# Word part of the pooled tables added by VectorE instead of TensorE, pool rows in fp32, in an eight-core transformer block

## Chip, cores and metric

One Trainium2 chip, all 8 cores; each core runs the same program on its own 4 of the 32 sequences and shares nothing with the others. The metric is the device time of the slowest core in microseconds (us), median of several executions.

## What is computed

The reference is a tokenizer ("tower") followed by a linear attention block and a mixture-of-experts block. Only the tower matters here:

```
h     = emb[chunks] + pos                      # 64 words, 8 positions per chunk, width 128
local = h + mlp2(ln(h))                        # lw1, gelu, lw2
summ  = local.mean(over the 8 positions) @ pool_w + pool_b
hmsg  = summ
3 rounds: messages from the 4 chunks before and the chunk itself, mlp2, mean,
          update mlp2, hmsg = ln(hmsg + upd)
logits = ln(local + hmsg @ bc_w + bc_b) @ head_w
h = logits; h += attention(ln(h)); h += experts(ln(h))
```

`local` depends only on the word (64) and the position (8), so the kernel makes it as a table of 512 rows, and the sum over a chunk is a product with a one-hot matrix.

## The kernel before, in words

All engines are programmed by hand in five queues (SyncE issues DMAs; TensorE, ScalarE, VectorE and GpSimd compute), each strictly in the order written, with named semaphores between them. There is no planner.

The opening has these steps. SyncE loads `words`, `small` (identity, biases, constants), the first part of `towerw` (semaphore `ld_mlp`), the ids, the rest of `towerw` (`ld_tow`) and `consts` (`ld_cst`), L333 to L341. VectorE adds word and position rows into `htab` (L1039: 4 tiles of 128 table rows), takes their statistics, GpSimd the reciprocal roots (L1398), VectorE the normalised rows `xt` (L1058). TensorE meanwhile multiplies `htab` by the identity (L377), which leaves its columns in the two banks of `local_bank`, where the second layer of the MLP later adds itself (`local_layer`, L433, `start=False`); VectorE copies them to `hcols` (L1052). TensorE runs filler products on a zero tile (`keep_warm`, L366), transposes `xt` (L385), and forms the folded weight lw2 @ pool_w and a bias column (L390, L391). ScalarE applies the gain and bias of the norm to the transposes (`lnT`, L818). TensorE then runs the first layer (L395) and, between its halves, hcols @ pool_w (L401); ScalarE takes the GELU `g1` (L823); TensorE adds g1 @ w2p (L407), and `pool_mm` is signalled. ScalarE copies the pooled table out as fp16 high part (`top_p`, L827), VectorE forms the low part (`table_p`, L1086), TensorE forms five small weight products (L414 to L419) and then multiplies both parts by the fp16 one-hot (L426). ScalarE reads three small products (L831 to L833), adds the bias, and makes `hT` (L836); `h_ready` starts the first round.

In each of three rounds TensorE multiplies `hT` by the message weights (L466 to L476), ScalarE and VectorE make five lagged GELUs (L866 to L869, L1110), TensorE sums them (L489), VectorE scales (L1112), ScalarE takes another GELU (L875), TensorE closes the row (L499), ScalarE squares it (L880), GpSimd takes the root (L1398), VectorE scales (L1120), and TensorE transposes back (L509). Other work sits in the gaps: in the first round `local_layer` (L433), `bx_table` (L441) and `local_copy` on ScalarE (L841), in the second `local_table` (L448), the fp16 splits of weights on ScalarE (L859, L873) and the two-part table for the logits (`local_top`, `local_rest`). SyncE issues the loads for attention and experts once `pool_mm` is 1 (L344). GpSimd, after its roots, adds `m1_both` (L1412), waits for the one-hot, clears `mT` and expands `pick` over the memory of the ids (L1416, L1417), then makes `hcount` in each round (L1425). Attention and experts follow and take the time from about 41 us on.

Of the kernel before, what the change touches and what calls it, by code (L numbers as in the profile page):

```python
# [20 lines left out]
F16 = mybir.dt.float16  # L21
# [28 lines left out]
def position(t):  # L50
# [21 lines left out]
T_L1, T_PW, T_L2T, T_L2, T_MA, T_MB, T_M2T, T_UA, T_UB, T_U2T, T_BCT, T_HW, T_END = (  # L72
    0, 256, 384, 640, 896, 1024, 1152, 1280, 1408, 1536, 1664, 1792, 1856)
# [28 lines left out]
def build(nc, ids, words, small, consts, towerw, attnw, w1, w2, out):  # L102
    with ExitStack() as ctx:
# [45 lines left out]
        hcols = sb("hcols", [P, 4, P])  # L149
# [5 lines left out]
        top_p = sb("top_p", [P, POS // 2, DT], F16)  # L155
        table_p = sb("table_p", [P, POS // 2, DT], F16)
# [205 lines left out]
        def _(pe):  # L362
# [11 lines left out]
            pe.wait_ge(s("ld_small"), 16)  # L374
            pe.wait_ge(s("htab_ready"), 2)
            for k in range(4):
                i = mm(PS[:, local_bank(k // 2), k % 2 * P:(k % 2 + 1) * P], htab[:, k, :], ident, start=k % 2 == 0, stop=False)  # L377
                if k % 2 == 1:
                    i.then_inc(s("hcol_mm"), 1)
            keep_warm(6, 4, 512, True)  # L380

            for k2 in range(2):
                for k in (2 * k2, 2 * k2 + 1):
                    pe.wait_ge(s("xt_ready"), k + 1)
                    nc.tensor.transpose(PS[:, 4 * k2, k % 2 * P:(k % 2 + 1) * P], xt[:, k, :], ident).then_inc(s("xtT"), 1)  # L385
                keep_warm(6, 2, 256, True)

            pe.wait_ge(s("ld_mlp"), 16)
            for f in range(2):
                mm(PS[:, B_FOLD, f * P:(f + 1) * P], tw[:, T_L2T + f * P:T_L2T + (f + 1) * P], tw[:, T_PW:T_PW + P])  # L390
            mm(PS[:, B_FOLD, 256:257], tw[:, T_PW:T_PW + P], tb[:, B_L2:B_L2 + 1]).then_inc(s("w2p_mm"), 1)  # L391
            for k in range(2):
                pe.wait_ge(s("lnT_ready"), k + 1)
                for f in range(2):
                    mm(PS[:, mlp_bank(f, k), 0:256], tw[:, T_L1 + f * P:T_L1 + (f + 1) * P], lnT[:, k * 256:(k + 1) * 256]  # L395
                       ).then_inc(s("mlp1"), 1)
                if k == 1:
                    pe.wait_ge(s("w2p_ready"), 2)
                pe.wait_ge(s("hcols_ready"), k + 1)
                for c in (2 * k, 2 * k + 1):  # L400
                    mm(PS[:, pool_bank(k), c % 2 * P:(c % 2 + 1) * P], hcols[:, c, :], tw[:, T_PW:T_PW + P],  # L401
                       start=c % 2 == 0, stop=False)
            for k2 in range(2):
                for f in range(2):
                    pe.wait_ge(s("g1_ready"), 2 * k2 + f + 1)
                    for k in (2 * k2, 2 * k2 + 1):
                        i = mm(PS[:, pool_bank(k2), k % 2 * P:(k % 2 + 1) * P], g1[:, f, k * P:(k + 1) * P], w2p[:, f, :],  # L407
                               start=False, stop=f == 1)
                i.then_inc(s("pool_mm"), 1)


# [3 lines left out]
            mm(PS[:, B_SMALL, 384:384 + P], tw[:, T_U2T:T_U2T + P], center)  # L415
            mm(PS[:, B_SMALL, 192:193], tw[:, T_UB:T_UB + P], tb[:, B_M2:B_M2 + 1])
            pe.wait_ge(s("gh_ready"), 1)
            mm(PS[:, B_SMALL, 0:D], center, gh[:, :])
            mm(PS[:, B_SMALL, 64:64 + D], fb_bc[:, :], tw[:, T_HW:T_HW + D]).then_inc(s("small_mm"), 1)  # L419

            pe.wait_ge(s("onehot_ready"), 1)
            for k2 in range(2):
                for table, ready in ((top_p, s("top_p_ready")), (table_p, s("table_p_ready"))):
                    pe.wait_ge(ready, k2 + 1)
                    for k in (2 * k2, 2 * k2 + 1):
                        i = mm(PS[:, B_SELF, 256:256 + NCHUNK], table[:, k, :], onehot[:, k, :],  # L426
                               start=k == 0 and table is top_p, stop=k == 3 and table is table_p)
            i.then_inc(s("summ"), 1)

            def local_layer(k2):  # L430

                for f in range(2):
                    i = mm(PS[:, local_bank(k2), 0:256], tw[:, T_L2 + f * P:T_L2 + (f + 1) * P],  # L433
                           g1[:, f, k2 * 256:(k2 + 1) * 256], start=False, stop=f == 1)
# [29 lines left out]
            for r in range(ROUNDS):  # L464
# [14 lines left out]
                if r == 0:  # L479
                    pe.wait_ge(s("small_read"), 3)  # L480
# [12 lines left out]
                elif r == 0:  # L493
                    local_layer(0)
# [3 lines left out]
                pe.wait_ge(s("t_gu"), r + 1)  # L498
                mm(PS[:, B_ROW, 0:DT], gu[:, :], u2c[:, :], start=False).then_inc(s("t_r"), 1)  # L499
# [297 lines left out]
        def _(act):  # L797
# [18 lines left out]
            for k in range(2):  # L816
                act.wait_ge(s("xtT"), 2 * k + 2)
                a(lnT[:, k * 256:(k + 1) * 256], PS[:, 4 * k, 0:256], bias=tb[:, B_LB:B_LB + 1],  # L818
                  scale=tb[:, B_LG:B_LG + 1]).then_inc(s("lnT_ready"), 1)
            for k in range(2):  # L820
# [4 lines left out]
            for k in range(2):  # L825
                act.wait_ge(s("pool_mm"), k + 1)
                a(top_p[:, 2 * k:2 * k + 2, :], PS[:, pool_bank(k), 0:256].rearrange("p (c n) -> p c n", c=2), ACT.Copy, scale=ST  # L827
                  ).then_inc(s("top_p_ready"), 1)
            a(take_high[:, :], ident, ACT.Copy, scale=sm[:, S_COL + 2:S_COL + 3]).then_inc(s("take_high_ready"), 1)
            act.wait_ge(s("small_mm"), 1)  # L830
            a(w2u[:, :], PS[:, B_SMALL, 256:256 + P]).then_inc(s("small_read"), 1)  # L831
            a(u2c[:, :], PS[:, B_SMALL, 384:384 + P]).then_inc(s("small_read"), 1)
            a(updb1_all[:, :], PS[:, B_SMALL, 192:193], bias=tb[:, B_U1:B_U1 + 1]).then_inc(s("small_read"), 1)  # L833
            act.wait_ge(s("w2p_ready"), 2)
            act.wait_ge(s("summ"), 1)
            a(hT[:, :], PS[:, B_SELF, 256:256 + NCHUNK], bias=pbias[:, :], scale=1.0 / (POS * ST)  # L836
              ).then_inc(s("h_ready"), 1)
            a(rt[:, DT:TAB], PS[:, B_SMALL, 0:D]).then_inc(s("rt_ready"), 1)
            a(hb[:, :], PS[:, B_SMALL, 64:64 + D]).then_inc(s("small_read"), 1)

            def local_copy(k):  # L841
                act.wait_ge(s("locb_ready"), 1)
                act.wait_ge(s("mlp2"), k + 1)
                a(local[:, 2 * k:2 * k + 2, :], PS[:, local_bank(k), 0:256].rearrange("p (c n) -> p c n", c=2),
                  bias=locb2[:, 0:1], scale=ST).then_inc(s("local_ready"), 1)
# [15 lines left out]
            act.wait_ge(s("small_read"), 3)  # L861
            for r in range(ROUNDS):
# [19 lines left out]
                if r == 0:  # L882
                    local_copy(1)
# [116 lines left out]
        def _(dve):  # L1000
# [49 lines left out]
            def hcols_copy(k2):  # L1050
                dve.wait_ge(s("hcol_mm"), k2 + 1)
                v.tensor_copy(hcols[:, 2 * k2:2 * k2 + 2, :], PS[:, local_bank(k2), 0:256].rearrange("p (c n) -> p c n", c=2)  # L1052
                              ).then_inc(s("hcols_ready"), 1)

            hcols_copy(0)
# [27 lines left out]

            for k in range(2):
                dve.wait_ge(s("top_p_ready"), k + 1)
                v.scalar_tensor_tensor(table_p[:, 2 * k:2 * k + 2, :],  # L1086
                                       PS[:, pool_bank(k), 0:256].rearrange("p (c n) -> p c n", c=2), ST,
                                       top_p[:, 2 * k:2 * k + 2, :], ALU.mult, ALU.subtract).then_inc(s("table_p_ready"), 1)

            def local_rest(pair):  # L1090
                dve.wait_ge(s("top_l_ready"), pair + 1)
                tt(table_l[:, 2 * pair:2 * pair + 2, :],
                   PS[:, loc_bank(pair), 0:2 * TAB].rearrange("p (c n) -> p c n", c=2),
                   top_l[:, 2 * pair:2 * pair + 2, :], ALU.subtract).then_inc(s("table_l_ready"), 1)
# [9 lines left out]
            for r in range(ROUNDS):  # L1104
# [4 lines left out]
                for d in range(1, LAGS):  # L1109
# [3 lines left out]
                   PS[:, B_AGG, 0:NCHUNK].rearrange("p (b n) -> p b n", b=NB), inv, ALU.mult).then_inc(s("t_upre"), 1)  # L1113
                if r == 2:
# [10 lines left out]
                if r == 0:  # L1125
                    dve.wait_ge(s("decay_raw"), 1)
# [258 lines left out]
        def _(pool):  # L1385
# [24 lines left out]

            pool.wait_ge(s("ld_tow"), 16)
# [3 lines left out]
            pool.wait_ge(s("onehot_ready"), 1)  # L1415
# [124 lines left out]
def laid_out(inputs):  # L1540
# [35 lines left out]
    def every(row):  # L1576
# [12 lines left out]
        "towerw": np.concatenate([t["lw1"], t["pool_w"], t["lw2"].T, tiles(t["lw2"], 2), tiles(t["msg_w1"], 2),  # L1589
# [26 lines left out]
```

## Time and profile before

| | us |
|---|---|
| runs before (3) | 119.98, 120.29, 118.93; median 119.98 |
| the profiled execution | 120.21 |
| span of its slowest core (core 5), first to last instruction | 118.7 |
| spans of its cores 0 to 7 | 117.7, 116.8, 116.0, 115.7, 117.1, 118.7, 117.2, 116.1 |
| mean granted clock of its cores 0 to 7, as a share of full | 0.986, 0.985, 1.000, 1.000, 0.985, 0.986, 0.985, 1.000 |
| busy on core 5: TensorE, VectorE, ScalarE, GpSimd | 106.6, 67.2, 66.2, 41.2 |

Times inside the span are counted from core 5's first instruction unless another core is named. The profiled execution took 1.5 us more than the span of its slowest core. Matmul records overlap, so start-to-start distances tell TensorE's pace, not the length of a record. An fp32 product shows as two matmul records.

### The profile page before, as it was taken

How to read it: one execution, taken by the hardware profiler on the slowest of the kernel's cores; microseconds unless marked ns; L12 is line 12 of the kernel's file. 1: busy time of each engine (PE TensorE's matmuls, PEld its weight loads, DVE VectorE, ACT ScalarE, POOL GpSimd, SP SyncE). 2: the span in 40 equal slices, each digit the busy share in tenths (PEclk: the TensorE clock that was granted, in tenths of full speed). 3: DMA queues.
4: the chain of work that ended last, by engine and by line, in shares of the span. 5: the costliest groups of instructions: out<-in, count | busy, mean ns of one | idle time of the engine just before them, and what ended most of it. 6: DMA issues, size and time to landing. Idle time of an engine off the chain costs nothing.

```text
span 118.7 us, 2806 instructions; the slowest of 8 cores (115.7 to 118.7 us)
## 1 busy us (share of the span) xinstructions
PE 106.6 (90%) x841; PEld 59.7 (50%) x841; DVE 67.2 (57%) x204; ACT 66.2 (56%) x160; POOL 41.2 (35%) x56
## 2 busy tenths in 40 slices
PE   3689997999899898999994999997999999899992
PEld 1177997779687643445552452543344232243371
DVE  1471522053255539899857479961865599365341
ACT  5099647549463593485175577415677756457500
POOL 7351521030110167388504004700480298007500
PEclk9999999999999999999999599999999999999999
DMA  1993019993000000000000000000000000000011
GB/s 28 263 270 139 0 8 240 210 182 101 0 6 0 0 0 0 6 3 3 6 3 0 0 0 6 0 0 0 6 3 0 0 0 0 6 0 3 0 44 44
DMA packets 1774, 4.68 MB, mean 39 GB/s; under 512 B 224, under 2 KB 736, under 8 KB 1632
## 3 DMA queue, kind: packets, MB, share of 16 engines
q1 hardware_dynamic: 1760, 4.51, 15.2%
q8 instruction: 7, 0.11, 0.4%
q14 instruction: 7, 0.06, 0.2%
HBM read 4.24 MB, written 0.26 MB: 38 GB/s over the span
## 4 chain that ended last, share of the span: by engine, by line
PE 67%; DVE 10%; issue 7%; POOL 5%; ACT 4%; DMA 4%; DVEq 0%; SPq 0%; ACTq 0%; POOLq 0%
PE PS L364 63%; DMA sm<-in_small 4%; POOL rstd_f L1398 2%; ACT hT L799 2%; DVE mtok L1261 1%; DVE rw L1258 1%; PE PS L638 1%; ACT square L799 1%; POOL rstd_a L1398 1%; DVE rw L1256 1%; POOL rstd_u L1398 1%; PE PS L526 1%; PE PS L509 1%; DVE rmax L1252 1%; POOL rstd_c L1398 1%
## 5 line engine op out<-in xcount | busy, mean ns | idle before, releaser
L799 ACT ACTIVATE gring<-PS,sm 128x512 f32<-128x512 f32 x36 | 22.9, 682 | 12.8 <-PE PS L364 12.8
L364 PE MATMUL PS<-gring,w_sb 128*64 128x512 f32 x72 | 19.4, 616 | 0.5 <-DVE yacc L1284 0.5
L364 PE MATMUL PS<-idle 128*128 128x128 f16 (+2 forms) x111 | 17.6, 304 | 1.9 <-DVE idle L1036 1.9
L364 PE MATMUL PS<-xs,w_hi 128*128 128x512 f16 x36 | 14.3, 396 | 0.0
L364 PE MATMUL PS<-xs,w_lo 128*128 128x512 f16 x36 | 14.1, 393 | 0.0
L364 PEld LDWEIGHTS PS<-idle 128*128 128x128 f16 x111 | 9.2, 105 | 7.2 <-issue 4.4
L364 PEld LDWEIGHTS PS<-xs,w_hi 128*128 128x128 f16 x36 | 3.5, 98 | 12.2 <-issue 9.9
L1197 DVE TENSOR_TENSOR probs<-PS,decay 128x512 f32<-128x512 f32 x12 | 7.7, 680 | 2.1 <-PE PS L364 2.1
L1444 POOL TENSOR_TENSOR probs<-probs,decay 128x512 f32<-128x512 f32 x4 | 5.1, 1271 | 9.9 <-ACT probs L799 9.8
L1398 POOL TENSOR_TENSOR rstd_c<-ve_c,minus_half 128x2 f32<-128x2 f32 x4 | 2.8, 706 | 12.0 <-DVE ve_c L1028 12.0
L1459 POOL TENSOR_TENSOR yacc<-yacc,ytmp 128x512 f32<-128x512 f32 x3 | 3.8, 1269 | 8.4 <-DVE ytmp L1293 8.4
L1398 POOL TENSOR_TENSOR rstd_u<-ve_u,minus_half 128x1 f32<-128x1 f32 x3 | 1.7, 554 | 14.3 <-ACT square L799 14.3
L364 PEld LDWEIGHTS PS<-gring,w_sb 128*64 128x64 f32 x72 | 3.7, 134 | 4.2 <-issue 3.1
L799 ACT ACTIVATE square<-PS,eps_col 128x128 f32<-128x128 f32 x11 | 3.9, 375 | 2.7 <-PE PS L364 2.5
L799 ACT ACTIVATE qk_hi<-PS 128x512 f16<-128x512 f32 x8 | 4.2, 599 | 2.1 <-PE PS L364 2.0
L364 PE MATMUL PS<-probs,vx 128*32 128x128 f32 x128 | 5.4, 279 | 0.0
L799 ACT ACTIVATE xs<-PS 64x256 f16<-64x256 f32 (+1 forms) x6 | 2.7, 446 | 4.5 <-PE PS L638 2.3
L1110 DVE TENSOR_TENSOR pre<-PS,a_sb 128x128 f32<-128x128 f32 x12 | 2.7, 283 | 4.3 <-ACT a_sb L799 4.3
L799 ACT ACTIVATE o<-PS 64x256 f32<-64x256 f32 x4 | 1.5, 378 | 6.3 <-PE PS L364 6.3
L1272 DVE COPY mb<-PS 128x512 f32<-128x512 f32 x4 | 2.7, 689 | 4.0 <-PE PS L364 4.0
L364 PEld LDWEIGHTS PS<-xs,w_lo 128*128 128x128 f16 x36 | 3.6, 99 | 2.1
L364 PE MATMUL PS<-pre,w2u 128*128 128x128 f32 (+4 forms) x30 | 4.5, 290 | 0.0
(203 smaller groups left out, 231.2 us busy)
## 6 DMA issues: line engine op xcount, KB each, us to landing
w_raw<-in_w SPq DMA_DIRECT2D x2, 576.0 KB, 9.7
tw<-in_towerw SPq DMA_DIRECT2D x1, 608.0 KB, 7.0
w_sb<-in_w SPq DMA_DIRECT2D x1, 576.0 KB, 11.7
wa<-in_attnw SPq DMA_DIRECT2D x1, 388.0 KB, 6.4
words_sb<-in_words SPq DMA_DIRECT2D x1, 320.0 KB, 3.5
tw<-in_towerw SPq DMA_DIRECT2D x1, 320.0 KB, 6.5
cst<-in_consts SPq DMA_DIRECT2D x1, 272.0 KB, 7.1
ids_sb<-in_ids SPq DMA_DIRECT2D x2, 128.0 KB, 5.6
```

The costliest lines, as they stand in the source:

```text
L364: return nc.tensor.matmul(o, lhsT, rhs, start=start, stop=stop, skip_group_check=True)
L509: nc.tensor.transpose(PS[:, B_TRN, 0:NCHUNK], rtok[:, :], ident).then_inc(s("t_T"), 1)
L526: i = nc.tensor.transpose(PS[0:D, t1_bank(h, c2), c2 * P:(c2 + 1) * P], xn[:, h, c2, :], ident)
L638: i = nc.tensor.transpose(PS[0:D, t2_bank(h, c2), c2 * P:(c2 + 1) * P], xn2[:, h, c2, :], ident)
L799: return nc.scalar.activation(o, i, f, **kw)
L1110: tt(pre[:, d, :], PS[:, B_NBR, N0 - d:N0 - d + NCHUNK], a_sb[:, :], ALU.add).then_inc(s("t_pre"), 1)
L1197: tt(probs[:, b, j, :].rearrange("p (a g c) -> p a g c", a=2, g=2), PS[:, score_bank(h, n), :].rearrange("p (a g c) -> p a g c", a=2, g=2) ...
L1252: ch.step(v.tensor_scalar(rmax[:, h, 3, :], rmax[:, h, 2, :], 1.0, None, ALU.add))
L1272: v.tensor_copy(mb[:, h, pr, :], PS[:, weight_bank(h, pr), :]).then_inc(s(f"m_loaded{h}{pr}"), 1)
L1398: g.tensor_tensor(rstd[key][:, cols], ve[key][:, cols], minus_half[:, cols], ALU.pow).then_inc(s("rstd_" + key), 1)
L1444: g.tensor_tensor(p, p, decay[:, 2 * j:2 * j + 2, :].rearrange("p (o g) c -> p o g c", o=1) .broadcast_to([P, 2, 2, CH]), ALU.mult).then_i ...
L1459: g.tensor_tensor(yacc[:, h, :], yacc[:, h, :], yraw(pr) if h == 0 else ytmp[:, pr % 2, :], ALU.add).then_inc(s("y_sum"), 1)
```

## The change

- The first layer's input: VectorE makes `lnT` from the transposes, not ScalarE. The products with the identity and hcols @ pool_w are gone. Fillers: 6 of 512 columns ahead of the transposes, none between.
- Pooled table: TensorE makes emb @ pool_w once (`wpw`, 128 columns), VectorE adds it to the g1 @ w2p result while it copies that to an fp32 `table32`. The position part goes into the bias as a mean (`posum`, reduced on VectorE, one product of one column, `pbias`). The product with the one-hot is in fp32, with a second, fp32 one-hot. `top_p` and `table_p` are gone.
- Local columns: GpSimd adds transposed words and positions (`htabT`); VectorE (not ScalarE) adds them and the bias to the second layer (`local_copy`). The factor ST moves to `local_top` and `local_rest`.
- Order: the one-hot product stands ahead of the small weight products; two of these (`head_tables`) move into the first round, with their two copies on ScalarE; `u2c` is copied behind the first round's GELUs.
- The first part of `towerw` grows by 136 columns (320 KB to 388 KB).

```diff
@@ tensor
-            for k in range(4):
-                i = mm(PS[:, local_bank(k // 2), k % 2 * P:(k % 2 + 1) * P], htab[:, k, :], ident, start=k % 2 == 0, stop=False)
-            keep_warm(6, 4, 512, True)
-            for k2 in range(2):
-                for k in (2 * k2, 2 * k2 + 1):
-                    pe.wait_ge(s("xt_ready"), k + 1)
-                    nc.tensor.transpose(...)
-                keep_warm(6, 2, 256, True)
+            keep_warm(6, 6, 512, True)
+            transposes(0)
             pe.wait_ge(s("ld_mlp"), 16)
             for f in range(2):
-                mm(PS[:, B_FOLD, f * P:(f + 1) * P], ...)
-            mm(PS[:, B_FOLD, 256:257], tw[:, T_PW:T_PW + P], tb[:, B_L2:B_L2 + 1]).then_inc(s("w2p_mm"), 1)
+                i = mm(PS[:, B_FOLD, f * P:(f + 1) * P], ...)
+            i.then_inc(s("w2p_mm"), 1)
+            mm(PS[:, 6, 256:256 + DT], tw[:, T_WT:T_WT + P], tw[:, T_PW:T_PW + P]).then_inc(s("wpw_mm"), 1)
+            transposes(1)
             for k in range(2):
                 pe.wait_ge(s("lnT_ready"), k + 1)
                 for f in range(2):
                     mm(PS[:, mlp_bank(f, k), 0:256], ...).then_inc(s("mlp1"), 1)
-                if k == 1:
-                    pe.wait_ge(s("w2p_ready"), 2)
-                pe.wait_ge(s("hcols_ready"), k + 1)
-                for c in (2 * k, 2 * k + 1):
-                    mm(PS[:, pool_bank(k), c % 2 * P:(c % 2 + 1) * P], hcols[:, c, :], tw[:, T_PW:T_PW + P], ...)
+            pe.wait_ge(s("posum_ready"), 1)
+            mm(PS[:, 1, 256:257], tw[:, T_PW:T_PW + P], posum[:, 1:2]).then_inc(s("pbias_mm"), 1)
+            pe.wait_ge(s("w2p_ready"), 1)
+            pe.wait_ge(s("wpw_ready"), 1)
             ...
+            pe.wait_ge(s("onehot_ready"), 1)
+            for k2 in range(2):
+                pe.wait_ge(s("table_ready"), k2 + 1)
+                for k in (2 * k2, 2 * k2 + 1):
+                    i = mm(PS[:, B_SELF, 256:256 + NCHUNK], table32[:, k, :], onehot32[:, k, :], start=k == 0, stop=k == 3)
+            i.then_inc(s("summ"), 1)
             pe.wait_ge(s("ld_tow"), 16)
             pe.wait_ge(s("ld_cst"), 16)
             ...
-            pe.wait_ge(s("onehot_ready"), 1)
-            for k2 in range(2):
-                for table, ready in ((top_p, s("top_p_ready")), (table_p, s("table_p_ready"))):
-                    ...
+            def head_tables():
+                pe.wait_ge(s("small_read"), 3)
+                pe.wait_ge(s("gh_ready"), 1)
+                mm(PS[:, B_SMALL, 0:D], center, gh[:, :])
+                mm(PS[:, B_SMALL, 64:64 + D], fb_bc[:, :], tw[:, T_HW:T_HW + D]).then_inc(s("small_mm"), 1)
             ...
                 elif r == 0:
+                    head_tables()
                     local_layer(0)
@@ scalar
-            for k in range(2):
-                act.wait_ge(s("xtT"), 2 * k + 2)
-                a(lnT[:, k * 256:(k + 1) * 256], PS[:, 4 * k, 0:256], ...).then_inc(s("lnT_ready"), 1)
             ...
-                a(top_p[:, 2 * k:2 * k + 2, :], ...).then_inc(s("top_p_ready"), 1)
+            act.wait_ge(s("pbias_mm"), 1)
+            a(pbias[:, :], PS[:, 1, 256:257], bias=tb[:, B_PB:B_PB + 1]).then_inc(s("pbias_ready"), 1)
             a(take_high[:, :], ...)
+            act.wait_ge(s("summ"), 1)
+            a(hT[:, :], PS[:, B_SELF, 256:256 + NCHUNK], bias=pbias[:, :], scale=1.0 / POS).then_inc(s("h_ready"), 1)
             act.wait_ge(s("small_mm"), 1)
             a(w2u[:, :], ...)
-            a(u2c[:, :], ...)
             a(updb1_all[:, :], ...)
             ...
+                if r == 0:
+                    a(u2c[:, :], PS[:, B_SMALL, 384:384 + P]).then_inc(s("small_read"), 1)
+                    act.wait_ge(s("small_read"), 2)
                 act.wait_ge(s("t_upre"), r + 1)
                 a(gu[:, :], upre[:, :], ACT.Gelu, bias=updb1_all[:, :]).then_inc(s("t_gu"), 1)
                 if r == 0:
-                    local_copy(0)
+                    head_copies()
@@ vector
-            hcols_copy(0)
             for k in range(4):
                 ...
-            hcols_copy(1)
+            normal_copy(0)
             dve.wait_ge(s("w2p_mm"), 1)
             v.tensor_copy(w2p[:, :, :], ...)
+            normal_copy(1)
+            dve.wait_ge(s("wpw_mm"), 1)
+            v.tensor_copy(wpw[:, :], PS[:, 6, 256:256 + DT]).then_inc(s("wpw_ready"), 1)
+            ch.step(v.tensor_reduce(posum[:, 0:1], tw[:, T_POS:T_POS + POS], op=ALU.add, axis=AX_X))
+            ch.settle()
+            v.tensor_scalar(posum[:, 1:2], posum[:, 0:1], 1.0 / POS, tb[:, B_L2:B_L2 + 1], ALU.mult, ALU.add)
             ...
+            v.tensor_scalar(onehot32[:, :, :], ids_sb[:, 0:POS // 2, :], ..., ALU.is_equal).then_inc(s("onehot_ready"), 1)
             v.tensor_scalar(onehot[:, :, :], ...).then_inc(s("onehot_ready"), 1)
             ...
-                v.scalar_tensor_tensor(table_p[:, 2 * k:2 * k + 2, :], ...)
+                dve.wait_ge(s("pool_mm"), k + 1)
+                tt(table32[:, 2 * k:2 * k + 2, :], PS[:, pool_bank(k), 0:256]..., wpw[:, :]..., ALU.add).then_inc(s("table_ready"), 1)
+            def local_copy(k):
+                dve.wait_ge(s("locb_ready"), 1)
+                dve.wait_ge(s("htabT_ready"), 2)
+                dve.wait_ge(s("mlp2"), k + 1)
+                v.scalar_tensor_tensor(local[:, 2 * k:2 * k + 2, :], PS[...], locb2[:, 0:1], htabT[...], ALU.add, ALU.add)
             ...
+                if r == 0:
+                    local_copy(0)      # behind upre
             ...
+                    local_copy(1)      # behind rtok, ahead of decay
@@ gpsimd, behind the two roots
+            pool.wait_ge(s("ld_mlp"), 16)
+            for o in range(2):
+                g.tensor_tensor(htabT[:, :, o, :], tw[:, T_WT:...]..., tw[:, T_POS + 4 * o:...]..., ALU.add).then_inc(s("htabT_ready"), 1)
-            pool.wait_ge(s("onehot_ready"), 1)
+            pool.wait_ge(s("onehot_ready"), 2)
```

## Rows read from the trace of the kernel before

**Rows 1.** Spans of two cores, with the mean granted clock.
```profile
core 5: 118.7 us, clock 0.986
core 6: 117.2 us, clock 0.985
```

**Rows 2.** The chain that ended last, in time: start, length, what.
```profile
18.04 0.39 ACT hT L799
```

**Rows 3.** Timeline of TensorE, core 5, 6 to 18: start, length, what.
```profile
6.31 2.05 PE L364 MATMUL PS<-sm,htab 128*128 128x128 f32 x8 [1.29 <-DMA sm<-in_small]
...
8.15 1.91 PE L364 MATMUL PS<-idle 128*128 128x512 f16 x4
...
9.86 0.63 PE L385 MATMUL PS<-sm,xt 128*128 128x128 f32 x2
...
11.17 0.61 PE L364 MATMUL PS<-tw 128*128 128x128 f32 x4
...
11.76 1.11 PE L364 MATMUL PS<-lnT,tw 128*128 128x256 f32 x4
...
14.46 1.95 PE L364 MATMUL PS<-w2p,g 128*128 128x128 f32 x16
...
17.64 0.28 PE L364 MATMUL PS<-onehot,table_p 128*128 128x128 f16 x2
```

**Rows 4.** Timeline of VectorE and ScalarE, core 5, 12 to 16.
```profile
12.00 0.42 DVE L1063 COPY w2p<-PS 128x256 f32<-128x256 f32 x1 [2.61 <-PE PS L364]
...
12.53 0.48 DVE L1069 TENSOR_SCALAR onehot<-ids_sb,sm 128x512 f16<-128x512 int32 x1
12.54 0.91 ACT L799 ACTIVATE g<-PS,sm 128x256 f32<-128x256 f32 x2 [0.76 <-PE PS L364]
...
13.72 0.06 DVE L1082 MEMSET PS<- 128x4 f32 x1
...
15.61 0.38 ACT L799 ACTIVATE top_p<-PS 128x256 f16<-128x256 f32 x1 [0.86 <-PE PS L364]
```

**Rows 5.** GpSimd, core 5: one group of its lines, one timeline row.
```profile
L1431 POOL TENSOR_TENSOR h_pb<-h_res,sm 128x256 f32<-128x256 f32 x2 | 1.5, 732 | 0.0
...
13.61 1.88 POOL L1417 CAST ids_sb<-cst 128x2048 f16<-128x2048 f32 x1
```

**Rows 6.** Timeline of core 5 in the first and the second round.
```profile
21.53 1.04 PE L364 MATMUL PS<-g,tw 128*128 128x256 f32 x4
...
22.73 0.46 PE L364 MATMUL PS<-u2c,gu 128*128 128x128 f32 x2 [0.16 <-ACT gu L799]
...
28.28 0.51 ACT L799 ACTIVATE w_hi<-w_raw 128x384 f16<-128x384 f32 x1
```

**Rows 7.** DMA: the issue; landing on core 5, on core 1 (us); traffic in 40 slices.
```profile
1.95 0.42 SPq L335 DMA_DIRECT2D tw<-in_towerw  x1
...
tw<-in_towerw SPq DMA_DIRECT2D x1, 320.0 KB, 6.5
...
tw<-in_towerw SPq DMA_DIRECT2D x1, 320.0 KB, 7.1
...
GB/s 28 263 270 139 0 8 240 210 182 101 0 6 0 0 0 0 6 3 3 6 3 0 0 0 6 0 0 0 6 3 0 0 0 0 6 0 3 0 44 44
```

**Rows 8.** Timelines of core 6 (three rows), core 1 and core 3.
```profile
6.58 1.03 PE L364 MATMUL PS<-idle 128*128 128x512 f16 x4
...
8.14 0.56 PE L385 MATMUL PS<-sm,xt 128*128 128x128 f32 x2 [0.54 <-DVE xt L1058]
...
12.79 0.39 PE L364 MATMUL PS<-w2p,g 128*128 128x128 f32 x2
...
12.63 0.61 PE L364 MATMUL PS<-w2p,g 128*128 128x128 f32 x4
...
10.65 0.70 DVE L1069 TENSOR_SCALAR onehot<-ids_sb,sm 128x512 f16<-128x512 int32 x1
```

**Rows 9.** One stretch of core 5: busy by engine, granted clock, DMA.
```profile
66.00:67.00 1.00, 1.00 (x5) 0.37 (x4) 0.79 (x2) 0.25 (x1) 0.00 (x0) 0.50 0.00 0
```

More of the change, by code:

```diff
@@ L148, in build @@
         g1 = sb("g1", [P, 2, 4 * P])
-        hcols = sb("hcols", [P, 4, P])
+        htabT = sb("htabT", [P, 4, 2, VOCAB])
+        wpw = sb("wpw", [P, DT])
+        posum = sb("posum", [P, 2])
+        onehot32 = sb("onehot32", [P, POS // 2, NCHUNK])
+        table32 = sb("table32", [P, POS // 2, DT])
         w2p = sb("w2p", [P, 2, DT])
@@ L407, in _ @@
                         i = mm(PS[:, pool_bank(k2), k % 2 * P:(k % 2 + 1) * P], g1[:, f, k * P:(k + 1) * P], w2p[:, f, :],
-                               start=False, stop=f == 1)
+                               start=f == 0 and k % 2 == 0, stop=f == 1)
                 i.then_inc(s("pool_mm"), 1)
+            pe.wait_ge(s("onehot_ready"), 1)
[4 more added lines that the diff above has]
+            i.then_inc(s("summ"), 1)
             pe.wait_ge(s("ld_tow"), 16)
@@ L433, in local_layer @@
                     i = mm(PS[:, local_bank(k2), 0:256], tw[:, T_L2 + f * P:T_L2 + (f + 1) * P],
-                           g1[:, f, k2 * 256:(k2 + 1) * 256], start=False, stop=f == 1)
+                           g1[:, f, k2 * 256:(k2 + 1) * 256], start=f == 0, stop=f == 1)
                 i.then_inc(s("mlp2"), 1)
@@ L824, in _, with head_copies @@
                       bias=tb[:, B_L1 + f:B_L1 + f + 1]).then_inc(s("g1_ready"), 1)
[L825 to L828, printed above, removed]
+            act.wait_ge(s("pbias_mm"), 1)
+            a(pbias[:, :], PS[:, 1, 256:257], bias=tb[:, B_PB:B_PB + 1]).then_inc(s("pbias_ready"), 1)
             a(take_high[:, :], ident, ACT.Copy, scale=sm[:, S_COL + 2:S_COL + 3]).then_inc(s("take_high_ready"), 1)
+            act.wait_ge(s("pbias_ready"), 1)
+            act.wait_ge(s("summ"), 1)
+            a(hT[:, :], PS[:, B_SELF, 256:256 + NCHUNK], bias=pbias[:, :], scale=1.0 / POS).then_inc(s("h_ready"), 1)
             act.wait_ge(s("small_mm"), 1)
             a(w2u[:, :], PS[:, B_SMALL, 256:256 + P]).then_inc(s("small_read"), 1)
-            a(u2c[:, :], PS[:, B_SMALL, 384:384 + P]).then_inc(s("small_read"), 1)
             a(updb1_all[:, :], PS[:, B_SMALL, 192:193], bias=tb[:, B_U1:B_U1 + 1]).then_inc(s("small_read"), 1)
[L834 to L845, printed above, removed]
+            def head_copies():
+                act.wait_ge(s("small_mm"), 2)
+                a(rt[:, DT:TAB], PS[:, B_SMALL, 0:D]).then_inc(s("rt_ready"), 1)
+                a(hb[:, :], PS[:, B_SMALL, 64:64 + D]).then_inc(s("small_read"), 1)
             def bx_copy():
@@ L853, in local_top @@
                 a(top_l[:, 2 * pair:2 * pair + 2, :],
-                  PS[:, loc_bank(pair), 0:2 * TAB].rearrange("p (c n) -> p c n", c=2), ACT.Copy).then_inc(s("top_l_ready"), 1)
+                  PS[:, loc_bank(pair), 0:2 * TAB].rearrange("p (c n) -> p c n", c=2), ACT.Copy, scale=ST
+                  ).then_inc(s("top_l_ready"), 1)
             def w1_high(k):
```

77 lines of the change are left out of this document (38 added, 39 removed).

## The prediction

> **What bounds the kernel now.** I read the spans of the cores first, then the chain of waits, then the timeline of the opening, then the same stretch on other cores. The execution took 120.21 and its slowest core, 5, spans 118.7 [rows 1]. The edits end where the first round begins or sit in gaps of the rounds, so the question is when `hT` is first ready, and whether the rounds keep their length. On core 5 the chain waits for `small`, takes TensorE up at 6.31 [rows 3] and reaches ScalarE's first `hT` at 18.04 [rows 2]. Between lies TensorE, busy with no pause worth a row until 17.92, where the last one-hot record ends (17.64 + 0.28) [rows 3]. So in the opening each TensorE record is path, and the work on VectorE and GpSimd is cover.
>
> TensorE's pace changes on the way: four fillers of 512 columns take 9.86 - 8.15 = 1.71, or 0.43 each, the 1.2 GHz level; behind them fp32 records of 128 columns follow each other at 0.11 ((1.95 - 0.28) / 15 for the pooled product) and of 256 at 0.22 ((1.04 - 0.38) / 3), the 2.4 GHz level [rows 3, 6]; the two transposes at 9.86 are already at this level, 0.63 for both with a tail of 0.42, so 0.21 apart.
>
> **The change, part by part (core 5).** The sum is made in the order of the queue.
>
> *To the folded weight.* Before, L390 starts at 11.17, 4.86 behind 6.31 [rows 3]. The eight records on `htab`, the four fillers and the four short ones behind the transposes go. In their place stand six fillers, 6 x 0.43 = 2.6, and two transposes, which now fall in the slow level: twice 0.21, 0.85 together. L390 starts at about 9.75, 1.4 earlier. `xt` no longer waits for the first `hcols` copy; it is cover, as fillers run to 8.9. The first part of `towerw` lands at 1.95 + 6.5 = 8.45 and grows by 68 KB, which at 270 GB/s is 0.25: 8.7, in time [rows 7].
>
> *To the pooled product.* Before, it starts 3.29 behind L390 (14.46 - 11.17). Out of this go the two records of the bias column (0.14) and the eight on `hcols`, 8 x 0.11 = 0.88. In come two records for `wpw` (0.22), two transposes (0.43) and two records of one column (0.14). That is -0.23: pooled product at 9.75 + 3.06 = 12.8, 1.65 earlier than 14.46 [rows 3]. It needs `lnT`: VectorE reads 256 columns out of PSUM in 0.42 (the w2p copy) [rows 4]; I take this, with the other end at a doubled 0.84. The second half is ready at about 11.5, the first layer gets there at 11.75. If it took 0.84, it would cost 0.2. The GELUs: the first before starts 0.78 behind its product, they follow at 0.44 [rows 3, 4], so the fourth ends at about 13.3, wanted at 14.2.
>
> *To hT.* `pool_mm` came 1.15 (15.61 - 14.46) behind the start of the pooled product for the first half [rows 3, 4], 0.9 more for the second (8 records of 0.11). Now: 13.95 and 14.85. VectorE's queue up to there: second `lnT` to 11.45, `wpw` 0.25, reduction of eight columns with its wait and the scaling 0.5 (ends: three records like the memset, 0.2, and twice 0.48), `locb` 0.1, two one-hots. One one-hot record is 0.48, and the next starts 0.4 behind; two are 0.8 (the fp32 one may write slower: up to 1.3). Then the five pieces to the memset, 0.85 [rows 4]. That is 13.95, a tie with `pool_mm`. The add that makes `table32` takes 0.42 (up to 0.84): second one 14.87 to 15.3, plus 0.14 to TensorE, four fp32 records at 0.11 and the tail 0.28: 16.05, `hT` at 16.15. Before: 18.04. **Gain 1.9.** Of this, 1.65 is the earlier start; 0.25 is one pass (VectorE) for two (ScalarE, VectorE) and the small products behind the one-hot product instead of ahead, less four fp32 records. At the far ends of the VectorE prices (queue 0.6 late, add 0.84) the second table is ready 0.85 later; the gain is then 1.05. At the near ends nothing more is gained, as the second add waits for `pool_mm`.
>
> *Rounds.* The small products (six records, 0.6) now run in the time of ScalarE's `hT` copy (0.39 and its semaphores); their reads on ScalarE, two instead of three, end near the wait for `t_self`, as before. `head_tables` adds four records, 0.44, between lags and `local_layer`. Before, `local_layer(0)` is done at 21.53 + 4 x 0.22 = 22.4, and the gu product starts at 22.73 [rows 6]: cover 0.33, so 0.1 is path (0.44 if the cover is gone, nothing if ScalarE is later). Behind it wait the first round's root and everything after. `u2c` on ScalarE falls in the time in which TensorE sums the last lag. `local_copy` on VectorE waits behind `upre` for `local_layer(0)` (23.1 in before's time), 0.42; the next thing there is `rtok`, which waits for GpSimd until 24.5. The second one and decay (1.2) end at 26.5 in before's time, wanted at 27.1. Cost nothing; without cover 0.42 each.
>
> *GpSimd.* Two adds of 256 columns, 0.73 each [rows 5], 1.5 together, from 8.7 to 10.2 (up to 1.27 each); `m1_both` waited for its load until 10.79 anyway. `pick` must follow the second one-hot (13.1): 0.5 and 1.88 [rows 5] end at 15.6, `hcount` is wanted at 16.5. Cover 0.9.
>
> *SyncE.* The weights are issued at `pool_mm`, 1.65 earlier; their first reader began with no wait at 28.28 [rows 6] and asks 1.8 earlier. The 0.15 is not seen.
>
> Sum: 1.9 - 0.1 = **1.8 less**. 120.21 becomes 118.4; the median of the runs, 119.98, becomes 118.2. I say 118.3, own range 117.8 to 118.8.
>
> *A port.* On core 3 the one-hot took 0.70, not 0.48, with GpSimd's `m1_both` beside it [rows 4, 8]: GpSimd's adds can lengthen VectorE's work. The Trainium skill, "SBUF — State Buffer", section "Who interferes with whom", says that a GpSimd instruction and a VectorE one in a two-port mode, or with two SBUF inputs, take a shared pair of ports and the later one stands still until the other ends. By that rule the new adds could hold up the last `xt` by a whole 0.73. On core 5 the second transposes come at 10.4 and the sum stays; on core 6, where TensorE waits for `xt` as it is, they would be some 0.5 late and that core's gain so much smaller, which is in the chance of the first rival.
>
> **The rivals.**
> 1. *The early cores set the end.* Core 6 was at 2.4 GHz already at 6.58 (four fillers in 1.03) and then waited for `xt` (0.54), so fewer fillers buy nothing there: the first two transposes stay at 8.14 [rows 8]. Then 0.4 to the second, `towerw` is in (8.7), and L390, `wpw`, two transposes (1.1), eight records (1.76) and 0.14 lead to the pooled product at 11.6 for 12.79: gain 1.2, and 0.15 more behind it. Where `towerw` lands as on core 1 (1.95 + 7.1 + 0.25 = 9.3) [rows 7], the product starts at 12.3 for 12.63 [rows 8]: gain 0.5 in all. Core 6, 117.2 [rows 1], would stand at 115.9, under core 5's 116.9, and set nothing. But in an execution in which no core is late for `small` the whole moves by only 0.5 to 1.3: middle 0.9, 119.1. For it: core 5 is 1.5 above core 6, and one of the three runs is 1.3 under the other two. Against: those two and the profiled one stand near 120.
> 2. *VectorE becomes the bound of the tables*, at the far prices above: gain 0.95, 119.1. Against: its reads of PSUM have a row.
> 3. *TensorE stays at 1.2 GHz past 9.86.* Its place is the stretch ahead of the first layer, where the change takes products out and puts one more wait (for `towerw`, ahead of the second transposes). Each us at the low level does half its work; later in the kernel a pause was followed by such a stretch, whole at 66 to 67 (clock 0.50) [rows 9]. The work from 9.86 to the first round is 5.7 at the high level; if all of it ran low, it is 5.7 longer, 124; if the rise came at the middle of it, 2.9 + 118.4 = 121.3. From 3.6 us at the low level on, the kernel is slower than before. Against: TensorE is as busy from 6.31 as before. I give 121.3.
> 4. *The low stretch at 65 to 68 falls away on the slowest core* as everything moves: five of the eight cores have a mean clock under 1.000. Some 3 us of it hold 1.5 of work at full pace, of which waits hide a part; I take 1.1: 117.2.
>
> **How the numbers follow.** Forecast 0.50; rival 1 0.20; rival 2 0.12; rival 3 0.08; rival 4 0.10. A measurement can tell about 1% (1.2 us) from no change: below 118.8 is faster. The forecast and rival 4 are (0.60), and a little of rivals 1 and 2; of these the most is within 1%; rival 3 and runs that scatter are slower: 0.64, 0.27, 0.09. The range leaves out rival 3 and part of 4: 117.3 to 119.6.
>
> **What would show it.** In the profile after: on a core late for `small`, L390's product near 9.75, pooled product near 12.8, `hT` near 16.1, the first gu product 4.8 behind the start of `hT`'s copy (before 22.73 - 18.04 = 4.69) and the rounds else unchanged; `table32` at `pool_mm` with no queue ahead; GpSimd's adds at 0.73. I am wrong if TensorE's records before the first layer stay at 0.43 per 512 past 10, if VectorE is busy when `pool_mm` comes, if the first round grows by over 0.3, or if the slowest core's opening gains under 1.2.

## The result

The changed kernel takes 0.9875 of the time before, 95% interval 0.9853 to 0.9898: 1.25%, some 1.5 us, where 118.3 for 119.98 had been predicted (0.986). The profiled execution took 118.36. That ratio leaves out disturbed executions, and here this matters: in 10 of the 21 of the changed kernel one to three cores show a mean clock near 0.971 and the time is 119.6 to 120.7, so the median of all 21 is 119.57 against 119.76 before. What these cores are is the main finding below.

### The profile page after: what moved, and what is told of

Same layout as the page of the kernel before. It is cut to its first block, busy times and chain, and to the rows that moved or that the text cites. A ratio compares the mean times of both kernels' runs of the same rounds, so it can differ in the third digit from the quotient of the medians.

```text
span 116.8 us, 2783 instructions; the slowest of 8 cores (115.3 to 116.8 us)
## 1 busy us (share of the span) xinstructions
PE 103.9 (89%) x825; PEld 57.0 (49%) x825; DVE 69.5 (60%) x209; ACT 63.7 (55%) x155; POOL 43.3 (37%) x58
## 4 chain that ended last, share of the span: by engine, by line
PE 65%; DVE 10%; issue 7%; DMA 6%; POOL 5%; ACT 3%; SPq 1%; DVEq 0%; ACTq 0%; POOLq 0%
PE PS L366 61%; DMA tw<-in_towerw 6%; POOL rstd_f L1413 2%; DVE mtok L1276 1%; DVE rw L1273 1%; ACT hT L802 1%; PE PS L641 1%; ACT square L802 1%; POOL rstd_a L1413 1%; DVE rw L1271 1%; POOL rstd_u L1413 1%; PE PS L529 1%; PE PS L512 1%; DVE rmax L1267 1%; POOL rstd_c L1413 1%
## 5 line engine op out<-in xcount | busy, mean ns | idle before, releaser
L366 PE MATMUL PS<-idle 128*128 128x128 f16 (+2 forms) x109 | 16.3, 297 | 2.6 <-DVE idle L1030 1.9
```

Source lines behind the costliest of these rows:

```text
L366: return nc.tensor.matmul(o, lhsT, rhs, start=start, stop=stop, skip_group_check=True)
```

## The profile after

First the spans and clocks of four of the cores after, for [rows 1].

```profile
core 0: 115.3 us, clock 1.000
...
core 3: 116.3 us, clock 1.000
...
core 5: 116.8 us, clock 0.985
core 6: 116.1 us, clock 0.985
```

The page's chain by line (part 4) has a new entry behind TensorE: it waits for the first part of `towerw`, where the chain before waited for `small`.

```profile
PE PS L366 61%; DMA tw<-in_towerw 6%; POOL rstd_f L1413 2%; DVE mtok L1276 1%; DVE rw L1273 1%; ACT hT L802 1%; PE PS L641 1%; ACT square L802 1%; POOL rstd_a L1413 1%; DVE rw L1271 1%; POOL rstd_u L1413 1%; PE PS L529 1%; PE PS L512 1%; DVE rmax L1267 1%; POOL rstd_c L1413 1%
```

The timeline of core 5's opening after, for [rows 3, 4]. Here `small` came early (TensorE restarts at 5.67, not 6.31), so core 5 is not the late core of the profile before; core 3 is.

```profile
5.67 1.46 PE L366 MATMUL PS<-idle 128*128 128x512 f16 x6 [0.77 <-DVE htab L1033]
...
8.20 0.56 PE L379 MATMUL PS<-sm,xt 128*128 128x128 f32 x2 [1.07 <-DVE xt L1046]
8.97 0.54 DVE L1051 TENSOR_SCALAR lnT<-PS,sm 128x256 f32<-128x256 f32 x1
...
9.63 0.91 PE L366 MATMUL PS<-tw 128*128 128x128 f32 x6 [0.87 <-DMA tw<-in_towerw]
...
10.59 2.07 PE L366 MATMUL PS<-lnT,tw 128*128 128x256 f32 x8
...
12.03 0.48 DVE L1069 TENSOR_SCALAR onehot<-ids_sb,sm 128x512 f32<-128x512 int32 x1
...
12.63 2.03 PE L366 MATMUL PS<-w2p,g 128*128 128x128 f32 x16
...
13.97 0.42 DVE L1089 TENSOR_TENSOR table<-PS,wpw 128x256 f32<-128x256 f32 x1
...
16.12 0.37 ACT L802 ACTIVATE hT<-PS,pbias 128x128 f32<-128x128 f32 x1 [2.45 <-PE PS L366]
...
20.78 0.44 PE L366 MATMUL PS<-u2c,gu 128*128 128x128 f32 x2
```

The reader is to see two pauses of TensorE: 1.07 ahead of the first transposes (the fillers are done, `xt` is not) and 0.87 ahead of the folded weight (for the load). Of the cores before, the early ones had at most the first, and shorter (0.54 on core 6 [rows 8]). The table add starts 0.05 behind the end of the memset, the last piece of the queue ahead of it (13.86, 0.06 long): a tie as predicted.

Core 3 is after's late core: its ScalarE starts on `small` at 6.0, where core 5's did at 6.15 before. Timeline of core 3 after:

```profile
6.16 2.72 PE L366 MATMUL PS<-idle 128*128 128x512 f16 x6 [1.15 <-DMA sm<-in_small]
8.67 0.63 PE L379 MATMUL PS<-sm,xt 128*128 128x128 f32 x2
9.38 1.59 PE L366 MATMUL PS<-tw 128*128 128x128 f32 x6
10.79 0.40 PE L379 MATMUL PS<-sm,xt 128*128 128x128 f32 x2
11.02 2.06 PE L366 MATMUL PS<-lnT,tw 128*128 128x256 f32 x8
...
16.55 0.37 ACT L802 ACTIVATE hT<-PS,pbias 128x128 f32<-128x128 f32 x1 [2.45 <-PE PS L366]
```

Late core against late core, `hT` begins at 16.55 for 18.04 [rows 2], 1.5 earlier; 0.15 of this is `small`, which came earlier. Counted from the start of ScalarE on `small`, `hT` follows by 10.55 for 11.89. Other late cores bear this out: 11.4 to 11.9 in the profile of e7, 10.0 to 10.2 on core 7 after and core 4 of e9. Over the eight cores the median of the start of `hT` goes from 16.5 to 15.8, only 0.8.

The late core is not the slowest after. From `hT` to the end of the span a core needs 99.7 to 99.9 where its mean clock is 0.999 or 1.000 and 100.5 to 100.7 where it is 0.985, because such a core spends some 3.5 in the second half of the kernel at half clock. Core 5, `hT` at 16.12 and clock 0.985, ends at 116.8; core 3, `hT` at 16.55 and clock 1.000, at 116.3. Before, core 5 had the late opening and the low stretch together.

## The experiments

Each was compared with the kernel before on its own chip. "0.97" below counts the executions in which some core has a mean clock of 0.94 to 0.98; of the 67 executions of the kernel before beside them, none has. A mean clock near 0.985 is one stretch of some 3.5 at half clock, near 0.971 two of them. So the count misses a core whose only low stretch lies in the opening. The ratios don't all hold the same kind of execution: those of e9 (two), e4 (two), e5 (four) and e10 (four) still contain some with such a core, the others none, so a difference of under 1% between a ratio of the one and of the other kind carries little.

**e1, e9: the changed kernel again.**

> The changed kernel once more, as the measure for the three beside it. Theory L (in the opening TensorE now waits for the first part of towerw on the cores where small comes early, and for its own slow fillers where small comes late): ratio to the kernel before 0.988, TensorE idle 0.2 to 1.0 us ahead of the folded weight on several cores, none on a core whose ScalarE starts at 5.9 or later. Rival Q (TensorE's queue alone bounds the opening on all cores): no such idle on the slowest core.

> The changed kernel again, on the same chip as e10 to e12. Theory W: ratio of the undisturbed runs 0.982 to 0.989; in about half of all runs one core or more has a mean clock near 0.971 and the run is near 120.

Ratios 0.9822 (0.9772 to 0.9873) and 0.9919 (0.9877 to 0.996); 0.97 in 4 of 6 and 7 of 12, medians of all 119.65 and 119.57. The four executions of e9 that have no such core and lie in its ratio took 117.9 to 118.3. In the profile of e1 four cores wait for the load, 0.48 to 1.62, more than the 0.2 to 1.0 of L; the core with the latest `small` (5, at 5.60) doesn't, as L said. That profile caught a core near 0.971, core 6, span 118.7. Its TensorE in the timeline:

```profile
5.41 2.03 PE L366 MATMUL PS<-idle 128*128 128x512 f16 x6 [0.39 <-DVE htab L1033]
7.93 0.56 PE L379 MATMUL PS<-sm,xt 128*128 128x128 f32 x2 [0.49 <-DVE xt L1046]
10.10 1.62 PE L366 MATMUL PS<-tw 128*128 128x128 f32 x6 [1.62 <-DMA tw<-in_towerw]
11.52 0.64 PE L379 MATMUL PS<-sm,xt 128*128 128x128 f32 x2
11.94 2.63 PE L366 MATMUL PS<-lnT,tw 128*128 128x256 f32 x8
```

and its stretches (TensorE busy is the second number behind the times, the granted clock the third from the end):

```profile
8.00:9.00 1.00, 0.48 (x2) 0.17 (x2) 0.85 (x4) 0.98 (x2) 0.08 (x1) 1.00 0.98 188
9.00:10.00 1.00, 0.00 (x0) 0.00 (x0) 0.24 (x1) 0.64 (x2) 0.00 (x0) 1.00 0.83 260
10.00:11.00 1.00, 0.90 (x4) 0.93 (x5) 0.00 (x0) 0.00 (x0) 0.90 (x2) 0.51 0.90 282
11.00:12.00 1.00, 1.00 (x7) 1.00 (x7) 0.42 (x1) 0.00 (x0) 0.28 (x1) 0.50 0.46 181
12.00:13.00 1.00, 1.00 (x4) 0.82 (x4) 0.74 (x3) 0.00 (x0) 0.39 (x1) 0.50 0.10 39
13.00:14.00 1.00, 1.00 (x6) 0.83 (x5) 0.89 (x6) 0.67 (x2) 0.06 (x1) 0.79 0.00 0
```

TensorE is idle but for two transposes from 7.4 to 10.1, the load lands 8.0 behind its issue, and the granted clock is 0.50, the 1.2 GHz level, from 10.05 to 13.4. Six records on `tw` take 1.62, not 0.91, and the pooled product starts 4.45 behind them, not 3.0. `hT` comes at 18.04, 10.11 behind the first transposes; on core 7 of this profile, which waits for no load and keeps its clock, it is 7.48. Of the 2.6 more the clock is 1.45 and the load the rest, about 1.2; this core has lost what the change gives. The profile of e9 caught a second one, core 1: pauses of 0.54 and 1.48, granted clock 0.50 from 9.3 to 12.7, `hT` at 17.35. Of the 24 cores of the three profiles of the changed kernel these two have the longest waits for the load (the next is 1.06) and are the only ones whose clock falls in the opening. Core 1 of e9:

```profile
9.45 1.62 PE L366 MATMUL PS<-tw 128*128 128x128 f32 x6 [1.48 <-DMA tw<-in_towerw]
...
10.00:11.00 1.00, 1.00 (x7) 1.00 (x6) 0.25 (x1) 0.00 (x0) 0.63 (x2) 0.50 0.82 311
```

**e2: the first load at its old size.** `T_WT` and `T_POS` point into the lw1 columns; 320 KB for 388. The word and position columns are left out, so the values are not the reference's; the instructions are the same.

> The 136 new columns of the first load are left out; the word and position operands are read from the lw1 columns instead, so those values are not the reference's. Same instructions, load of 320 KB as before. Theory L: the load lands 0.25 us earlier, the folded weight starts up to 0.25 earlier on cores that wait for it, the whole 0.1 to 0.3 us less than e1. Rival Q: no difference.

Ratio 0.9817 (0.9781 to 0.9853), level with e1's; but 0.97 in none of 6, and the median of all is 117.65 against e1's 119.65 on the same chip. In the profiles the landings are 5.4 to 6.9 (median 5.9) for e1's 5.8 to 8.0 (median 6.6): 68 KB cost 0.7, not the 0.25 of their bytes. Over all fourteen profiles the median landing is 6.6 to 7.15 in the six with 388 KB and 5.7 to 6.35 in the eight with 320. L had the direction of the landing right and its size wrong; the 0.1 to 0.3 less that L expected of the whole is not there in the ratios (0.06), and the 2.0 between the medians is the absence of cores near 0.971, six executions against six.

**e3: second transposes ahead of the wait.**

```diff
             transposes(0)
+            transposes(1)
             pe.wait_ge(s("ld_mlp"), 16)
...
-            transposes(1)
```

> The second pair of transposes goes ahead of the wait for the load, and VectorE makes both halves of lnT before it copies the folded weight. Theory L: 0.43 us of transposes fall into the wait, the first layer starts 0.3 to 0.45 us earlier on waiting cores; the whole 0.2 to 0.4 less than e1. Rival Q: the same work in another order, no difference (within 0.1).

On waiting cores the first layer starts 0.73 behind the folded weight, not 0.96, and the pooled product follows it by 1.87, not 2.04: 0.4 in all, which is L's 0.3 to 0.45, though only 0.23 of it lies ahead of the first layer. The whole does not show it: 0.9842 (0.9804 to 0.988), from three executions; the other four took 127.4 to 128.4, with cores at a mean clock near 0.83. 0.97 in 2 of 7, both among these four. On core 7, whose `ids` and `consts` landed late, VectorE made TensorE wait 1.17 for the table: the place of rival 2 of the prediction, by another cause.

**e4: nine fillers.** `keep_warm(6, 6, 512, True)` becomes `keep_warm(6, 9, 512, True)`.

> Nine fillers of 512 columns instead of six ahead of the first transposes. Theory C (the mean clock of 0.971 that single cores of the changed kernel show comes from the pause ahead of the first transposes, in which the clock falls again on some cores): no core under 0.98 in the fast runs and hardly any at all, and the median over all runs nearer the fast ones. Cost where small is late: up to 3 x 0.43 = 1.3 us; early cores nothing, since the three last for 0.64 in a pause of 1.0. Rival (the clock has nothing to do with the pause): as many cores under 0.98 as in e1, and the time 0 to 1.3 us more.

Ratio 0.9888 (0.9853 to 0.9923), 0.8 us dearer than e1's, within the 0 to 1.3 of both theories; 0.97 in 2 of 6, so C's "no core under 0.98" missed; worst execution 118.92 where e1's was 120.23. Core 0 of its profile waits 1.46 for the load, with no pause ahead of the transposes, and keeps its clock. Fewer and cheaper, not gone; six executions cannot carry more.

**e5, e10: the load split, in two ways.** e5 loads the 136 columns behind the first 640 and moves the `wpw` product behind the first layer, with `pe.wait_ge(s("wpw_ready"), 1)` still ahead of the pooled product. e10 loads them behind the ids, makes `wpw` in bank 1 and waits for it and `posum` behind the pooled product.

> The first load is 320 KB again; the 136 word and position columns come in a load of their own behind it, and their product stands behind the first layer. Theory W (the longer first load makes TensorE wait ahead of the folded weight, and where the wait is long its clock falls to half for some 3 us): landing of the first part 5.4 to 6.9 us behind its issue, no core at a mean clock of 0.97, all runs at 117.0 to 118.4 as in e2, ratio to before 0.982. Rival D (these slow cores come and go with the chip's state, and e2 was lucky): cores at 0.97 in about half of the runs, median above 119.

> e5 without the wait that e5 put in: the first load is 320 KB, the 136 columns are loaded behind the ids, wpw is made ahead of the pooled product in another bank, and TensorE asks for its copy and for posum only behind the pooled product. Theory W: from the start of the first layer to the pooled product 2.0 to 2.1 us, not e5's 2.8; fewer cores near 0.971 than in e9; median over all runs 0.5 to 1.5 us under e9. Rival (the landing of the first load doesn't depend on its size): landing times and cores near 0.971 as in e9.

Both missed. e5: 0.9927 (0.9893 to 0.9962), 0.97 in 5 of 13. e10: 1.0044 (1.0001 to 1.0087), 0.97 in 7 of 10. The causes are in their profiles. In e5 first layer to pooled product takes 2.8 or more, for 2.0: the product for `wpw`, its copy and two semaphores now stand in line. Its landings were up to 7.6 for 320 KB as well, so the small load does not promise an early one. Its slowest core, 6, had the load at 7.6, pauses of 0.67 and 1.27, and the granted clock at 0.50 from 9.6 to 13.0, its only low stretch: mean clock 0.986, a core that the count misses:

```profile
10.00:11.00 1.00, 1.00 (x6) 1.00 (x6) 0.00 (x0) 0.00 (x0) 1.00 (x2) 0.50 0.74 286
...
66.00:68.00 2.00, 1.68 (x19) 0.72 (x18) 1.37 (x3) 1.57 (x3) 0.00 (x0) 1.00 0.01 4
```

In e10 that wait is nearly gone (2.0 to 2.2), but `hT` comes 4.0 to 5.25 behind the pooled product (median 4.9), not 3.5. Core 6 of e10:

```profile
12.03 0.22 DVE L1075 COPY fb_bc<-sm 128x128 f32<-128x128 f32 x1
12.05 1.95 POOL L1440 CAST ids_sb<-cst 128x2048 f16<-128x2048 f32 x1
12.16 1.91 DVE L1077 COPY ub_bc<-sm 128x128 f32<-128x128 f32 x1
...
14.00 0.21 DVE L1079 COPY rt<-cst 128x128 f32<-128x128 f32 x1
...
14.86 0.75 DVE L1091 TENSOR_TENSOR table<-PS,wpw 128x256 f32<-128x256 f32 x2
...
15.43 1.13 PE L367 MATMUL PS<-onehot,table 128*128 128x128 f32 x8 [1.81 <-DVE table L1091]
```

A copy of 0.22 lasts 1.91: it starts behind GpSimd's cast and ends with it. The same shows on seven of the eight cores (1.87 to 1.91); on core 3 the cast starts behind the copies, none is stretched, and `hT` comes 3.97 behind the pooled product. That is the port rule of the Trainium skill ("SBUF — State Buffer", "Who interferes with whom") at full price. In the changed kernel the cast starts near the end of these copies or behind them, and none takes over 0.71. TensorE then waits 1.81 for the table, and on cores 2 and 5 of e10 the clock falls about 1 behind the end of that pause (second `hT` 8.4 and 8.5 behind the first, not 7.5). So the cores near 0.971 of e10 have another pause behind them than those of the changed kernel, and their number says nothing for or against W.

**e6, e11: split and order together.** As e5 and e10, with e3's order, and the copies that wait for `towerw` and `consts` behind the table adds.

> As e5, with the second transposes ahead of the wait for the load as in e3, and VectorE's copies that wait for towerw and consts behind the two table adds. Theory W: as e5, hT of each core 0.2 to 0.4 us earlier, the whole 117.0 to 117.8, ratio 0.978 to 0.982. Rival: the slowest core is set by the low stretch at 65 us, and 0.3 us of the opening disappear in the scatter: as e5.

> e10 with the second transposes ahead of the wait for the load, and the copies that need towerw and consts behind the table adds. Theory W: another 0.2 to 0.4 us off the opening of each core, and the shortest pause ahead of the folded weight: fewest cores near 0.971, median lowest of the four. Rival (a stretch of 1.2 GHz after 62 us sets the slowest core): as e10 within 0.3.

e6: 0.9921 (0.9881 to 0.996), 0.97 in 2 of 12, median of all 119.49; it has e5's wait in it. So both e6 and e5 are above the 0.982 expected. e11 has `hT` at 14.8 to 16.1 (median 15.3, as e2), the earliest of the kernels that keep the values, and two of its executions took 118.14 and 118.15; the other four, at 127 to 128.5 with cores at a mean clock near 0.83, give no ratio, and one of them has a core near 0.971. Whether it beats the changed kernel stays open.

**e7: the kernel before with the longer load.** 136 unread columns in its first load.

> The kernel before, with the 136 columns in its first load and nothing that reads them. Theory W in its narrow form (TensorE of before is kept busy by the identity products and fillers until the load is there, so that a later landing costs it little): landing 0.7 later as in e1 against e2, time within 0.4 us of before, a few cores at 0.97 or none. In its wide form (the load alone is what hurts, in either kernel): cores at 0.97 in half of the runs and 0.5 to 1.5 us more than before.

Ratio 0.9965 (0.9941 to 0.999), landings 5.9 to 8.1, 0.97 in 1 of 12. So the longer load does not hurt the kernel before, as the narrow form of W said: its TensorE has work until 8.9 to 9.4 on the early cores, and one of them waits 0.44. The load alone is not enough, then. That the work taken away is needed as well fits all runs; a short load alone doesn't cure it, as e5, e6 and e10 show, which change more besides.

**e8: only `lnT` on VectorE. e12: only the fp32 tables.** Both on the kernel before.

> The kernel before with one part of the change: lnT made by VectorE, not ScalarE. My account of the change gives this part nothing on a core late for small, where TensorE's queue is full, and 0.2 to 0.3 us on cores whose first layer waited for ScalarE: ratio 0.997 to 1.000. Rival (ScalarE was the bound of the opening): 0.5 us or more, ratio under 0.996.

> The kernel before with one part of the change: the pooled table copied once by VectorE in fp32 and multiplied by an fp32 one-hot, in place of a high and a low part. My working: one pass of 0.42 for two passes (0.38 and 0.42) with a semaphore between, 0.5 less, and the fp32 one-hot product 8 records of 0.11 for 8 of 0.055, so hT 0.1 to 0.3 earlier, ratio 0.997 to 1.000. Rival (the tables were the gain): ratio under 0.993.

e8: 0.997 (0.9943 to 0.9996), as my account had it, though the interval reaches the rival's 0.996. e12: 1.0087 (1.0059 to 1.0115), slower by 1 us, outside both. TensorE of e12, core 0:

```profile
12.61 1.95 PE L364 MATMUL PS<-w2p,g 128*128 128x128 f32 x16
14.40 0.39 PE L364 MATMUL PS<-tw 128*128 128x128 f32 x2
...
15.24 0.39 PE L364 MATMUL PS<-tw,fb_bc 128*128 128x64 f32 x2
15.46 1.11 PE L364 MATMUL PS<-onehot,table 128*128 128x128 f32 x8
```

TensorE has no pause: the ten small records behind the pooled product (1.06) hid the copies of the table in the kernel before, top and low part alike. Making one pass of two gave nothing; the fp32 records, 0.11 for 0.055, cost 8 x 0.055 = 0.44 in full, and pooled product to `hT` is 4.06 for before's 3.58. That is half of the 1 us; where the rest comes from is open. What brings 4.06 to the 3.49 of the changed kernel is, by subtraction, the order, small products behind the one-hot product; no run changed the order alone.

## Why the prediction was right, and where it was not

- *Time and mechanism.* 1.8 less was forecast, 1.5 is measured, and the place is right: late core against late core, the opening is 1.3 to 1.5 shorter, for the 1.9 of the sum, and the first round keeps its length (`hT` to gu product 4.66 on core 5; 4.8 forecast, 4.69 before). The four records of `head_tables` do show behind the gu GELU, as 0.1; that GELU begins 3.99 behind `hT`, for 4.14 before, which pays for them, by a cause that no run isolates.
- *How near the number came is in part luck.* The profiled execution took 118.36 for 118.3, but its late core has `hT` at 16.55 where 16.15 was forecast, from a `small` that came 0.15 earlier. A core that is late and has the low stretch as well, as core 5 before, would end at about 16.55 + 100.7 = 117.25 (an estimate from these rows) and not at 116.8. And the measured ratio leaves out the executions with a core near 0.971, about half.
- *The rest of the kernel: 0.25 longer, not forecast.* From `hT` to the end, cores at full clock need 99.7 to 99.9 after and 99.5 before. The rounds are not longer (second `hT` 7.36 behind the first, before 7.41); the difference shows at about 63, where TensorE begins its products of `xs` with `w_hi` (48.13 to 48.15 behind `hT` on cores 0, 2 and 3 after, 47.91 to 47.93 on cores 2, 3 and 7 before). Its cause is open.
- *To the folded weight: right.* 9.38 on a core that starts at 6.16, where the sum (3.44 behind the start) gives 9.6.
- *To the pooled product: 0.6 short on the late core.* The step put TensorE at 2.4 GHz from 9.86. On core 3 six records on `tw` took 1.59, and pooled product follows them by 3.68, not 3.06; on core 5, where the clock was up, by 3.00. TensorE's faster pace was carried over from the profile before, as if it came at a fixed time. It comes at 9.86 on core 5 before and at about 10.8 on core 3 after, though TensorE starts at 6.31 and 6.16 and is busy in both. The granted clock in the rows reads 1.00 through this stretch on both cores, so only the distance of the records shows it (0.21 to 0.23 for fp32 records of 128 columns, then 0.11). Two stretches, core 5 before and core 3 after, TensorE busy second, granted clock third from the end:

```profile
9.00:9.50 0.50, 0.50 (x3) 0.22 (x2) 0.39 (x2) 0.48 (x2) 0.00 (x0) 1.00 0.99 344
...
10.00:10.50 0.50, 0.50 (x4) 0.50 (x4) 0.00 (x0) 0.49 (x2) 0.50 (x1) 1.00 0.92 244
```

This is rival 3 in a small form, on the core that the sum is about.
- *lnT 0.54, not 0.42; one-hot in fp32 0.48, as in fp16; table add 0.42; GpSimd's adds 0.59, not 0.73.* None was on the path.
- *The load: mis-sized.* "0.25: 8.7, in time" became landings of 5.2 to 7.5 behind the issue (median 6.9; before 6.15), and the wait for it was on the chain of the slowest core, 0.87.
- *To hT: 3.49 for 3.35, and half of its reason wrong.* The step gave 0.25 to one pass for two and the order, less the fp32 records; 0.09 is there (3.58 to 3.49). "One pass for two" was worth nothing by e12, fp32 cost 0.44, and the order, by subtraction, gave 0.57.
- *Rival 1* (early cores gain 0.5 to 1.3): true, 0.8 by the median. In the profiled execution its condition came too: the slowest core, 5, is not late for `small`.
- *Rival 4* (the low stretch falls away on the slowest core, worth 1.1): it stayed. Its worth is right: 0.9, 100.68 on core 5 for 99.75 on core 3.
- *Rival 3* (clock low past 9.86, its place the new wait for `towerw`), given 0.08: this is what takes half of the executions back to 120. It came in a weaker form than its price of 121.3: the early cores lost their gain and no more. The step that failed is the "against", "TensorE is as busy from 6.31 as before": it is true of a late core, and the pauses are on the early ones.
- *The port.* On core 2 after, the adds began at 8.46 among the `xt` and these four took 1.79, for 1.35 on core 2 before: 0.44 more, of the 0.73 that the prediction allowed.

```profile
7.92 1.79 DVE L1046 TENSOR_SCALAR xt<-htab,mv_t,rstd_t 128x128 f32<-128x128 f32 x4 [0.77 <-POOL rstd_t L1413]
...
8.46 1.18 POOL L1428 TENSOR_TENSOR htabT<-tw 128x256 f32<-128x256 f32 x2
```

Open: why some cores with two pauses of about the same sum keep their clock (1.07 and 0.87 on core 5 after, 1.06 and 1.06 on core 0 of e1, against 0.49 and 1.62 on core 6 of e1) and others not; whether e2's freedom from such cores is the landing alone, as e5 landed later on another chip, or the luck of six executions; and a version with `pick` moved off VectorE's copies wasn't tried.

## What to carry to other kernels

Work that is taken from an engine's queue may have been the cover of a load whose landing scatters from core to core; look at the landings of all cores, not of the slowest alone, before you call the load in time. Price a saved pass by what runs beside it: here the pass was hidden and the dearer records were not. And when two kernels differ in how often a core's clock falls, read all executions with each core's clock, besides the ratio.

## What the chip showed that I had not expected

- 68 KB more in one early load of 320 KB moved its landing by 0.7 in the median (5.9 to 6.6), almost three times the 0.25 that its bytes take at the 270 GB/s of [rows 7]. The scatter over cores is larger than either: 5.0 to 8.1 behind the issue, at both sizes.
- Two pauses of 0.5 and 1.6 us of TensorE, with 0.56 of work between, were followed by 3.4 us at a granted clock of 0.50 (e1, core 6), and one of 1.8 by the same (e10, cores 2 and 5); the same pause on core 6 of e10 was not.
- A 0.22 us copy on VectorE lasted 1.91 beside a GpSimd cast of 1.95, and some copy did so on seven of eight cores.
- TensorE ran at half pace in the opening (0.43 for 512 columns) while the granted clock in the rows read 1.00.
